# Second product of the first mix in three f16 passes for all eight units, with the halves made by ScalarE, GpSimd and VectorE

## The chip, the cores and the metric

One Trainium2 chip, all 8 of its cores. Each core runs the same program on its own data and none waits for another. The metric is the device time of one execution in microseconds (us), which is the time of the slowest core. Cores 0 to 3 lie on one die, cores 4 to 7 on the other.

## The reference

The input is x of shape (2, 1024, 128). Six blocks follow each other, each reading a layer norm of x and adding to x: a gated mixture of eight experts ("MoE"), a causal attention, the same MoE again, a two-expert mixture ("mix"), a second attention, the mix again. The change lies in the first mix only. Cut to what matters:

```python
def _L1_ffn_ref(x, W1, b1, W2, b2, ln_gamma, ln_beta, Wr, br):
    h = layernorm(x) * ln_gamma + ln_beta
    probs = softmax(h @ Wr + br)                     # 8 experts, 7 of them equal
    W1s, W2s = clean and perturbed weights           # so 2 different experts
    act = gelu(x @ W1s[e] + b1s[e])                  # first product, 128 -> 512
    y = act @ W2s[e] + b2s[e]                        # second product, 512 -> 128
    return sum_e probs[e] * y                        # x = x + 0.5 * this
```

The perturbed weights depend on order statistics of the clean ones, which earlier stages search for.

## The kernel before

Each core holds 1024 tokens as 8 tiles of 128. A mix has 8 units: 2 experts of 4 quarters each, a quarter being 128 of the 512 hidden columns. For unit n the kernel computes "hidden n" (first product on TensorE, three f16 passes, 6 matmuls of 512 columns), "act n" (ScalarE applies the gelu, PSUM to the f32 buffer `fh`, a ring of 3), and "output n" (second product on TensorE, f32 `fh` as the stationary operand, f32 weights `m2f` or `m2p` moving, accumulated over the four quarters of an expert in PSUM). VectorE then multiplies an expert's sum by its gate weight and adds it to x ("combine").

Order on TensorE (`ffn_tensor`): hidden 0, hidden 1, then for each n hidden n+2 and output n. Between them lie small pieces of the gate: after hidden 3 the transposes of the second layer norm (L1416), after hidden 4 the logits (L1423), after hidden 6 the transposes of the gate weights (L658), and after output 5 the bias product (L672). The last two units are interleaved by token halves: output 6 first half, output 7 first half, output 6 second half, output 7 second half. Then come 26 matmuls whose result nobody reads (L344), which keep TensorE busy while VectorE normalises.

Each engine runs its own queue in program order. VectorE, before it enters the loop over units, computes the second layer norm of the mix (`norm_vector` with `n2`, L318 to L338), which feeds the gate. ScalarE runs act n in order, with two steps of the gate after act 2 (`features`, L1434) and after act 3 (`probs`, L1439, which changes the function table before and after). GpSimd first computes the perturbed weights (`perturb_gpsimd`, L1379 to L1395), then splits the weights of the second attention into f16 halves (`attn1_weights_gpsimd`, L1530 and L1532): WQ, WK, WV and PJ, one after the other through one f32 buffer, so that SyncE loads the next (`attn1_weights_sync`) only when the split of the one before it is done. GpSimd then waits for the end of the mix.

In the two MoE stages some units already run their second product in three f16 passes ("halved" units: `halve_scalar` makes the high half on ScalarE, `halve_unit` the low half on GpSimd, `three` issues the passes). The rings `fH` and `fL` of halves have 2 slots.

Of the kernel before, what the change touches and what calls it, by code (L numbers as in the profile page):

```python
# [17 lines left out]
F16 = mybir.dt.float16  # L18
# [8 lines left out]
D = 128  # L27
# [81 lines left out]
def build(nc, a):  # L109
    with ExitStack() as ctx:  # L110
# [6 lines left out]
        def sems(prefix, names, **more):  # L117
            return record(**{n: sem(f"{prefix}_{n}") for n in names.split()}, **more)
# [105 lines left out]
        HB = 3  # L224
        WCUT = DFF + FC // 2 * D
        HALVED = [n_ for n_ in range(FC * HALVED_EXPERTS) if n_ % 2]

        def cut_at(e):
# [3 lines left out]
                    ("u2", TOK, F32), ("hT", TOK, F32), ("t0", DFF, F32), ("t1", DFF, F32),  # L232
                    ("hH", 2 * TOK, F16), ("hL", 2 * TOK, F16)])
        fH, fL = (v.rearrange("p (s n) -> p s n", s=2) for v in (ff.hH, ff.hL))
# [145 lines left out]
        def ffn_sems(k):  # L380
            names = "h1 act y x hi lo"
            bias = dict(gT=bsem.gT, gTs=bsem.gTs, b2=bsem.b2, xb=bsem.xb, c0=NCH * k)
            return sems(f"f{k}", names, **bias)
# [57 lines left out]
        def split_second(pool, e):  # L441
# [4 lines left out]
            nc.gpsimd.tensor_tensor(lo, wf[:, e % 2, DFF:WCUT], hi, ALU.subtract).then_inc(split.lo2, 1)  # L446

        def halve_unit(pool, f, n):
# [8 lines left out]
        def halve_scalar(act, f, n):  # L457

            i = HALVED.index(n)
            act.wait_ge(f.act, n + 1)  # L460
            if i >= 2:
                act.wait_ge(f.y, NCH * (HALVED[i - 2] + 1))
            nc.scalar.activation(fH[:, i % 2, :], fh[:, n % HB, :], ACT.Copy).then_inc(f.hi, 1)  # L463
# [21 lines left out]
        def ffn_tensor(pe, f, ne, n_, weights, bias, search=None, gate=(), ready=None):  # L485
# [22 lines left out]
            def outputs(n, chunks=range(tk.chunks)):  # L508
# [3 lines left out]
                if ne == E1 and n == FC:  # L512
                    pe.wait_ge(ptb.w, 4)
                halved = ne == E0 and n in HALVED
                w = slice(q * D, (q + 1) * D)
                if ne == E0 and e < HALVED_EXPERTS:
                    w = slice(DFF + q // 2 * D, DFF + (q // 2 + 1) * D) if halved else slice(q // 2 * D, (q // 2 + 1) * D)
                for c in chunks:
                    if halved:
                        pe.wait_ge(f.lo, NCH * HALVED.index(n) + c + 1)  # L520
                        if c == 0:
                            pe.wait_ge(split.lo2, e + 1)
                    elif c == 0:
                        pe.wait_ge(f.act, n + 1)
# [3 lines left out]
                    for t in range(tk.per_chunk):  # L528
                        r = slice((c * tk.per_chunk + t) * P, (c * tk.per_chunk + t + 1) * P)
                        first, past = q == 0 and t == 0, q == FC - 1 and t == tk.per_chunk - 1  # L530
                        if halved:
                            h = HALVED.index(n) % 2
                            m = three(pe, b[:, t * D:(t + 1) * D], (fH[:, h, r], fL[:, h, r]),
                                      (wh[:, w], wl[:, w]), False, past, skip=True)
                        else:
# [28 lines left out]
        def ffn_scalar(act, f, ne, tk, func, b1, weighted_bias, gate=(), search=None):  # L564
# [4 lines left out]
            for n in range(ne * FC):  # L569
# [6 lines left out]
                nc.scalar.activation(dst, pre, func, bias=bias).then_inc(f.act, 1)  # L576
                if ne == E0 and n in HALVED:
                    halve_scalar(act, f, n)
                if 2 <= n < 2 + len(gate):
# [14 lines left out]
        def ffn_vector(dve, f, ne, tk, xs, bias, search=None, gate=(None, None), last_step=None, few=False):  # L594
# [746 lines left out]

        ptb = sems("ptb", "chain b1 w hi lo scaled")

# [734 lines left out]
        def _(pool):  # L2078
# [207 lines left out]
```

## Time and profile before

| | us |
|---|---|
| median of 3 runs (553.3 to 555.79) | 553.93 |
| the profiled execution's own time | 560.16 |
| its span, on its slowest core (core 7) | 558.4 |
| spans of all cores | 542.4 to 558.4 |
| TensorE busy on core 7, share of the span | 498.4, 89% |
| VectorE, ScalarE, GpSimd busy | 360.4, 324.2, 185.5 |

The first mix runs on core 7 from about 401.5 to 438.6 us of the span and on core 0 from about 405.8 to 438.2. Times in the rows are counted from the start of each core's span; "idle before" in brackets is the time that the engine stood still ahead of the row, and what ended it.

### The profile page before, as it was taken

To read this page: it belongs to the slowest core of one execution; us is meant where nothing else is said; L and a number is where in the kernel's file an instruction comes from. 1 tells how busy PE (TensorE), PEld (TensorE's weight loads), DVE (VectorE), ACT (ScalarE), POOL (GpSimd) and SP (SyncE) were. 2 spreads that over 40 slices of the span, in tenths; PEclk is the share of its full clock that TensorE was granted. 3 is DMA by queue.
4 is the path that set the end of the run, shared out by engine and by line. 5 is a ranking of instruction groups with operands and counts; after the bars stand their busy time and mean duration, and the time that the engine had idled before them with its cause. 6 is when DMAs were issued, how large, how long until landed. Compare 5 with 4: busy or idle time off the path is not lost.

```text
span 558.4 us, 10892 instructions; the slowest of 8 cores (542.4 to 558.4 us)
## 1 busy us (share of the span) xinstructions
PE 498.4 (89%) x4289; PEld 315.7 (57%) x4289; DVE 360.4 (65%) x978; ACT 324.2 (58%) x463; POOL 185.5 (33%) x235
## 2 busy tenths in 40 slices
PE   7999999987768788798889998999999977799986
PEld 4677776853222323232357776778587634467755
DVE  5966867576977787851178679631831777777553
ACT  3777687514475665647539877763253045848724
POOL 5655547200012222212103424359440127245400
PEclk9899999999995999967999999999977876878877
DMA  7622323110000000000000211000130022211000
GB/s 162 213 89 78 104 74 114 38 39 2 1 0 1 1 1 1 2 1 1 2 1 0 71 35 48 2 11 1 33 73 0 1 56 58 54 35 30 2 1 9
DMA packets 12244, 20.24 MB, mean 36 GB/s; under 512 B 3225, under 2 KB 6690, under 8 KB 12066
## 3 DMA queue, kind: packets, MB, share of 16 engines
q1 hardware_dynamic: 12194, 19.55, 12.6%
q8 instruction: 34, 0.56, 0.4%
q14 instruction: 16, 0.13, 0.1%
HBM read 12.04 MB, written 4.33 MB: 29 GB/s over the span
## 4 chain that ended last, share of the span: by engine, by line
PE 70%; DVE 15%; ACT 9%; issue 3%; DMA 1%; SPq 1%; ACTq 0%; DVEq 0%
PE psum L536 16%; PE psum L295 9%; PE psum L296 8%; PE psum L297 8%; PE psum L961 7%; ACT arena L1069 4%; PE psum L916 3%; PE psum L941 2%; DVE mx L1134 2%; DVE x L612 2%; DVE mx L1892 2%; PE psum L344 2%; PE psum L1613 1%; PE psum L1585 1%; PE psum L672 1%
## 5 line engine op out<-in xcount | busy, mean ns | idle before, releaser
L576 ACT ACTIVATE arena<-psum,b 128x1024 f32<-128x1024 f32 (+1 forms) x80 | 82.9, 1041 | 34.3 <-PE psum L297 33.8
L1134 DVE TENSOR_REDUCE mx<-psum 128x8 f32<-128x1024 f32 x72 | 85.5, 1219 | 23.5 <-PE psum L941 18.3
L1069 ACT ACTIVATE arena<-psum 128x1024 f32<-128x1024 f32 x72 | 71.5, 1025 | 36.9 <-PE psum L916 36.6
L454 POOL TENSOR_TENSOR arena<-arena 128x512 f16<-128x512 f32 x48 | 54.8, 1162 | 100.3 <-ACT arena L463 100.3
L536 PE MATMUL psum<-ws,arena 128*128 128x128 f32 x640 | 79.2, 278 | 4.0 <-DVE x L612 4.0
L536 PEld LDWEIGHTS psum<-ws,arena 128*128 128x128 f32 x640 | 76.2, 192 | 8.8 <-issue 5.9
L1111 POOL TENSOR_SCALAR_AFFINE_SELECT arena<-arena 128x256 f32<-128x256 f32 x64 | 26.0, 406 | 146.5 <-ACT arena L1069 146.5
L612 DVE SCALAR_TENSOR_TENSOR x<-psum,gw,x 128x128 f32<-128x128 f32 x144 | 39.1, 341 | 31.3 <-PE psum L536 25.9
L295 PE MATMUL psum<-uH,ws 128*128 128x512 f16 x128 | 49.2, 384 | 0.2 <-ACT arena L576 0.2
L296 PE MATMUL psum<-uH,ws 128*128 128x512 f16 x128 | 49.2, 385 | 0.0
L297 PE MATMUL psum<-uL,ws 128*128 128x512 f16 x128 | 49.0, 383 | 0.0
L961 PE MATMUL psum<-arena 128*32 128x384 f32 (+3 forms) x480 | 42.9, 471 | 0.0
L941 PE MATMUL psum<-arena 32*128 32x128 f16 (+2 forms) x336 | 28.9, 273 | 13.2 <-ACT arena L1069 10.8
L344 PE MATMUL psum<-identb 128*128 128x512 bf16 x140 | 35.7, 415 | 3.0 <-POOL maskt L2088 3.0
L916 PE MATMUL psum<-arena 32*128 32x512 f16 (+3 forms) x192 | 30.4, 362 | 5.3 <-ACT arena L1069 2.6
L1797 ACT ACTIVATE arena<-psum 128x512 f32<-128x512 f32 x36 | 21.6, 599 | 23.2 <-PE psum L1616 23.1
L295 PE MATMUL psum<-ws,arena 128*128 128x128 f16 x192 | 33.4, 219 | 0.0
L297 PE MATMUL psum<-ws,arena 128*128 128x128 f16 x192 | 33.4, 219 | 0.0
L296 PE MATMUL psum<-ws,arena 128*128 128x128 f16 x192 | 33.4, 219 | 0.0
L368 ACT ACTIVATE uH<-psum 128x512 f16<-128x512 f32 (+1 forms) x11 | 6.4, 578 | 45.5 <-PE psum L353 45.5
L1257 ACT ACTIVATE miss<-m2a,edge 128x512 f16<-128x512 uint16 x32 | 22.7, 712 | 14.9 <-DVE edge L1292 14.8
L1257 ACT ACTIVATE miss<-key_in,edge 128x512 f16<-128x512 uint16 x32 | 22.7, 711 | 11.2 <-DVE edge L1292 11.1
(314 smaller groups left out, 1119.4 us busy)
## 6 DMA issues: line engine op xcount, KB each, us to landing
kept<-ws SPq DMA_DIRECT2D x8, 512.0 KB, 3.5
ws<-kept SPq DMA_DIRECT2D x8, 512.0 KB, 3.6
arena<-arena SPq DMA_DIRECT2D x24, 128.0 KB, 2.3
arena<-in_W SPq DMA_DIRECT2D x6, 384.0 KB, 6.1
arena<-in_PJ SPq DMA_DIRECT2D x2, 512.0 KB, 6.4
ws<-in_W SPq DMA_DIRECT2D x6, 128.0 KB, 6.1
x<-in_x SPq DMA_DIRECT2D x2, 256.0 KB, 3.8
arena<-in_W SPq DMA_DIRECT2D x2, 256.0 KB, 4.8
```

The source lines that it names most:

```text
L295: pe.matmul(out, lH, rH, start=start, stop=False, skip_group_check=skip)
L296: pe.matmul(out, lL, rH, start=False, stop=False, skip_group_check=skip)
L297: return pe.matmul(out, lH, rL, start=False, stop=stop, skip_group_check=skip)
L344: nc.tensor.matmul(bank[1], identb[:, :], identb[:, :].unsqueeze(1).to_broadcast([P, TPC, P]), start=True, stop=True)
L454: nc.gpsimd.tensor_tensor(fL[:, i % 2, r], fh[:, n % HB, r], fH[:, i % 2, r], ALU.subtract).then_inc(f.lo, 1)
L536: m = nc.tensor.matmul(b[:, t * D:(t + 1) * D], fh[:, n % HB, r], wo[:, w], start=first, stop=past, skip_group_check=True)
L576: nc.scalar.activation(dst, pre, func, bias=bias).then_inc(f.act, 1)
L612: m = nc.vector.scalar_tensor_tensor(out=xs[:, tt, :], in0=out_bank(e, c, tk)[:, t * D:(t + 1) * D], scalar=gw[:, e, tt:tt + 1], in1=xs[:, ...
L916: m = nc.tensor.matmul(o_[:, at:at + w_], k0[r, g, kt * P:(kt + 1) * P], q0[r, g, q:q + w_], start=True, stop=True)
L961: m = nc.tensor.matmul(bank[6 + qc][32 * j:32 * j + 32, q:q + w_], v0[:, kt, HG * g + j, :], probs_of(g, j // 2, h)[:, j % 2, c:c + w_], s ...
L1069: nc.scalar.activation(probs_of(g, hp, h).rearrange("p j n -> p (j n)"), slot0("s", v), ACT.Exp, scale=float(DH0) ** -0.5).then_inc(n.exp, 1)
L1134: nc.vector.reduce_max(mx0[:, b % 2, :, at:at + 3 * step + 1:step], o_.rearrange("p (j s n) -> p j s n", j=2, n=P), AX_X).then_inc(n.mxd, 1)
```

## The change

All eight units of the first mix become halved units. The f32 second-product weights of both experts are split into f16 halves `m2H` and `m2L` in the arena (`mix_seconds`, on GpSimd: expert 0 ahead of the perturbation, expert 1 behind it). After each act n ScalarE writes the high half of the activations (`halve_scalar`, one more 128x1024 instruction per unit). The low half is made by GpSimd for units 1, 2, 3 and 7 and by VectorE for units 0, 4, 5 and 6 (`mix_lows`, two 128x512 instructions per unit). Output n waits for the low half of its tokens, and issues three f16 matmuls a tile instead of one f32 matmul. The second mix is not changed.

```diff
+        MIX_HALVED = list(range(FC * E1))
+        MIX_ON_POOL = (1, 2, 3, 7)
...
+        def low_ready(f, ne, n):
+
+            if ne == E0:
+                return f.lo, NCH * HALVED.index(n)
+            on_pool = n in MIX_ON_POOL
+            made = [v for v in MIX_HALVED if (v in MIX_ON_POOL) == on_pool]
+            return (f.lo if on_pool else f.lod), NCH * made.index(n)
+
+        def mix_lows(eng, f, n):
+
+            on_pool = n in MIX_ON_POOL
+            (eng.wait_ge)(f.hi, n + 1)
+            for c in range(NCH):
+                r = EVERY.columns(c)
+                if on_pool:
+                    nc.gpsimd.tensor_tensor(fL[:, n % 2, r], fh[:, n % HB, r], fH[:, n % 2, r],
+                                            ALU.subtract).then_inc(f.lo, 1)
+                else:
+                    nc.vector.tensor_tensor(fL[:, n % 2, r], fh[:, n % HB, r], fH[:, n % 2, r],
+                                            ALU.subtract).then_inc(f.lod, 1)
+
+        def mix_seconds(pool, k):
+
+            nc.gpsimd.tensor_copy(m2H[:, k, :], (m2f, m2p)[k][:, :]).then_inc(ptb.hi2, 1)
+            pool.wait_ge(ptb.hi2, k + 1)
+            nc.gpsimd.tensor_tensor(m2L[:, k, :], (m2f, m2p)[k][:, :], m2H[:, k, :], ALU.subtract).then_inc(ptb.lo2, 1)
...
-            i = HALVED.index(n)
+            i = units.index(n)
             act.wait_ge(f.act, n + 1)
             if i >= 2:
-                act.wait_ge(f.y, NCH * (HALVED[i - 2] + 1))
+                act.wait_ge(f.y, NCH * (units[i - 2] + 1))
             nc.scalar.activation(fH[:, i % 2, :], fh[:, n % HB, :], ACT.Copy).then_inc(f.hi, 1)
...
                     if halved:
-                        pe.wait_ge(f.lo, NCH * HALVED.index(n) + c + 1)
-                        if c == 0:
+                        sem_, made = low_ready(f, ne, n)
+                        pe.wait_ge(sem_, made + c + 1)
+                        if c == 0 and ne == E1:
+                            pe.wait_ge(ptb.lo2, e + 1)
+                        elif c == 0:
                             pe.wait_ge(split.lo2, e + 1)
...
+                            halves_ = (wh[:, w], wl[:, w]) if ne == E0 else (m2H[:, e, w], m2L[:, e, w])
+                            m = three(pe, b[:, t * D:(t + 1) * D], (fH[:, h, r], fL[:, h, r]), halves_,
+                                      first, past, skip=True)
...
             for n in range(units):
+                if ne == E1 and n in halved_units(ne, tk) and n not in MIX_ON_POOL:
+                    mix_lows(dve, f, n)
...
             for n_ in HALVED:
                 halve_unit(pool, moe[1].f, n_)
+            mix_seconds(pool, 0)
             ffn_gpsimd(pool)
+            pool.wait_ge(ptb.w, 4)
+            mix_seconds(pool, 1)
+            for n_ in MIX_ON_POOL[:-1]:
+                mix_lows(pool, mix[0].f, n_)
             attn1_weights_gpsimd(pool, tn1, (mix[0].n2.u, mix[0].n2.u0 + T))
+            mix_lows(pool, mix[0].f, MIX_ON_POOL[-1])
             pool.wait_ge(*done[4])
```

GpSimd's queue at the end of the second MoE and in the first mix, before: the last step of the perturbation, the four splits, and then the clearing for the second attention, which waits for the end of the mix.

```order
L1391 TENSOR_TENSOR m2p<-m2f,arena 128x512 [waits ptb_chain]
L1530 CAST arena<-arena 128x256 [waits t1_wload]
L1532 TENSOR_TENSOR arena<-arena 128x256 [waits t1_whi]
L1530 CAST arena<-arena 128x256 [waits t1_wload]
L1532 TENSOR_TENSOR arena<-arena 128x256 [waits t1_whi]
L1530 CAST arena<-arena 128x256 [waits t1_wload]
L1532 TENSOR_TENSOR arena<-arena 128x256 [waits t1_whi]
L1530 CAST arena<-arena 128x2048 [waits norm_u,t1_wload]
L1532 TENSOR_TENSOR arena<-arena 128x2048 [waits t1_whi]
L1818 MEMSET arena 64x1024 [waits f2_x]
```

The same queue in the change, from the low halves of unit 3 on (L470 makes a low half, and `f2_hi` counts ScalarE's high halves).

```order
L470 TENSOR_TENSOR arena<-arena 128x512 [waits f2_hi]
L470 TENSOR_TENSOR arena<-arena 128x512
L1570 CAST arena<-arena 128x256 [waits t1_wload]
L1572 TENSOR_TENSOR arena<-arena 128x256 [waits t1_whi]
L1570 CAST arena<-arena 128x256 [waits t1_wload]
L1572 TENSOR_TENSOR arena<-arena 128x256 [waits t1_whi]
L1570 CAST arena<-arena 128x256 [waits t1_wload]
L1572 TENSOR_TENSOR arena<-arena 128x256 [waits t1_whi]
L1570 CAST arena<-arena 128x2048 [waits norm_u,t1_wload]
L1572 TENSOR_TENSOR arena<-arena 128x2048 [waits t1_whi]
L470 TENSOR_TENSOR arena<-arena 128x512 [waits f2_hi]
L470 TENSOR_TENSOR arena<-arena 128x512
```

The four splits now stand behind the low halves of unit 3, and the low halves of unit 7 behind the four splits.

VectorE's queue in the change where the mix begins (L342 is the last step of the second layer norm, L473 makes a low half, L1490 begins the gate).

```order
L342 TENSOR_SCALAR arena<-u,mv,nrm 128x128 [waits chain]
L342 TENSOR_SCALAR arena<-u,mv,nrm 128x128 x7
L473 TENSOR_TENSOR arena<-arena 128x512 [waits f2_hi]
L473 TENSOR_TENSOR arena<-arena 128x512
L1490 TENSOR_TENSOR ga<-psum,br 128x64 [waits m0_z]
```

Before, L338 (the same step) was followed by the gate at once; now the low halves of unit 0 stand between, behind the whole second layer norm.

TensorE's queue in the change at the first half of output 7 (three f16 passes a tile; the first row waits for GpSimd's count `f2_lo` and for the split weights).

```order
L299 MATMUL psum<-arena 128x128 [waits ptb_lo2,f2_lo]
L300 MATMUL psum<-arena 128x128
L301 MATMUL psum<-arena 128x128
L299 MATMUL psum<-arena 128x128
L300 MATMUL psum<-arena 128x128
```

Before, one f32 matmul a tile stood here, which waited for act 7 alone.

## Rows read from the trace of the kernel before

**Rows 1.** Spans of cores and their mean granted TensorE clock.

```profile
core 0: 551.5 us, clock 0.934
core 4: 545.6 us, clock 0.953
core 7: 558.4 us, clock 0.906
```

**Rows 2.** Timeline, TensorE, core 0: start, duration, engine, line, operation, count.

```profile
410.11 1.95 PE L536 MATMUL psum<-m2f,arena 128*128 128x128 f32 x16
...
411.89 0.38 PE L295 MATMUL psum<-uH,m1H 128*128 128x512 f16 x1
...
413.19 1.04 PE L1416 MATMUL psum<-ident,arena 128*128 128x128 f32 x8
...
430.92 2.05 PE L672 MATMUL psum<-b,gT 2*128 2x128 f32 x16
432.90 5.47 PE L536 MATMUL psum<-m2p,arena 128*128 128x128 f32 x32
438.20 5.77 PE L344 MATMUL psum<-identb 128*128 128x512 bf16 x26
```

**Rows 3.** Timeline, TensorE, core 7, second MoE: a halved unit, then an f32 unit.

```profile
357.69 0.22 PE L295 MATMUL psum<-ws,arena 128*128 128x128 f16 x1
...
359.03 0.38 PE L295 MATMUL psum<-uH,ws 128*128 128x512 f16 x1
...
372.30 1.95 PE L536 MATMUL psum<-ws,arena 128*128 128x128 f32 x16
374.09 0.38 PE L295 MATMUL psum<-uH,ws 128*128 128x512 f16 x1
```

**Rows 4.** Timeline, VectorE, core 0: last step of the second norm.

```profile
410.73 2.14 DVE L338 TENSOR_SCALAR arena<-u,mv,nrm 128x128 f32<-128x128 f32 x8
```

**Rows 5.** Timeline, ScalarE, core 0: gate features, then act 3.

```profile
413.82 1.45 ACT L1434 ACTIVATE arena<-psum,bet,gam 128x512 f32<-128x512 f32 x2 [2.40 <-PE psum L1416]
415.16 1.11 ACT L576 ACTIVATE arena<-psum,b 128x1024 f32<-128x1024 f32 x1
```

**Rows 6.** Timeline, GpSimd, core 0: the four splits of attention weights.

```profile
398.86 0.40 POOL L1530 CAST arena<-arena 128x256 f16<-128x256 f32 x1
...
402.14 0.40 POOL L1530 CAST arena<-arena 128x256 f16<-128x256 f32 x1 [2.13 <-DMA arena<-in_WK]
...
405.55 0.40 POOL L1530 CAST arena<-arena 128x256 f16<-128x256 f32 x1 [2.26 <-DMA arena<-in_WV]
...
414.28 1.89 POOL L1530 CAST arena<-arena 128x2048 f16<-128x2048 f32 x1 [7.58 <-DMA arena<-in_PJ]
416.25 4.07 POOL L1532 TENSOR_TENSOR arena<-arena 128x2048 f16<-128x2048 f32 x1
```

**Rows 7.** Groups by line and shape, whole span, core 7: count, busy us, mean ns.

```profile
L454 POOL TENSOR_TENSOR arena<-arena 128x512 f16<-128x512 f32 x48 | 54.8, 1162 | 100.3 <-ACT arena L463 100.3
L463 ACT ACTIVATE arena<-arena 128x1024 f16<-128x1024 f32 x24 | 25.4, 1057 | 0.8
L437 POOL CAST ws<-arena 128x512 f16<-128x512 f32 x6 | 3.7, 611 | 0.5 <-DMA arena<-in_W 0.5
```

**Rows 8.** One line's durations (ns, min/median/max): VectorE, second attention.

```profile
L1904 DVE TENSOR_TENSOR arena<-arena x18: 669/692/1600, 474.4 to 528.1; 128x512 f16<-128x512 f32 x18
```

**Rows 9.** Timeline, GpSimd, core 7: first step of the perturbation.

```profile
371.07 0.24 POOL L1379 TENSOR_SCALAR arena<-fewer 128x4 f32<-128x4 f32 x1 [2.62 <-DVE thr L1303]
```

**Rows 10.** Timeline, TensorE, core 7, first mix: output 0, and the end.

```profile
405.89 1.97 PE L536 MATMUL psum<-m2f,arena 128*128 128x128 f32 x16
...
438.60 7.00 PE L344 MATMUL psum<-identb 128*128 128x512 bf16 x26
```

**Rows 11.** Timeline, TensorE, core 4: outputs 6 and 7.

```profile
427.16 3.84 PE L536 MATMUL psum<-m2p,arena 128*128 128x128 f32 x32
```

**Rows 12.** Stretches of core 7: busy of five engines, granted clock, DMA share, GB/s.

```profile
430.00:435.00 5.00, 5.00 (x37) 4.71 (x36) 1.37 (x2) 1.01 (x1) 0.00 (x0) 0.81 0.00 0
...
460.00:465.00 5.00, 1.70 (x7) 0.63 (x6) 3.87 (x7) 0.06 (x1) 0.92 (x2) 0.50 0.22 52
...
470.00:475.00 5.00, 5.00 (x61) 3.31 (x59) 3.96 (x10) 3.56 (x8) 4.94 (x6) 0.81 0.01 3
```

More of the change, by code:

```diff
@@ L232, in build @@
                     ("u2", TOK, F32), ("hT", TOK, F32), ("t0", DFF, F32), ("t1", DFF, F32),
-                    ("hH", 2 * TOK, F16), ("hL", 2 * TOK, F16)])
+                    ("hH", 2 * TOK, F16), ("hL", 2 * TOK, F16),
+                    ("m2H", E1 * FC * D, F16), ("m2L", E1 * FC * D, F16)])
+        m2H, m2L = (v.rearrange("p (e n) -> p e n", e=E1) for v in (ff.m2H, ff.m2L))
         fH, fL = (v.rearrange("p (s n) -> p s n", s=2) for v in (ff.hH, ff.hL))
@@ L380, in ffn_sems @@
         def ffn_sems(k):
-            names = "h1 act y x hi lo"
+            names = "h1 act y x hi lo lod"
             bias = dict(gT=bsem.gT, gTs=bsem.gTs, b2=bsem.b2, xb=bsem.xb, c0=NCH * k)
@@ L446, in split_second, with halved_units @@
             nc.gpsimd.tensor_tensor(lo, wf[:, e % 2, DFF:WCUT], hi, ALU.subtract).then_inc(split.lo2, 1)
+        def halved_units(ne, tk):
+            return HALVED if ne == E0 else MIX_HALVED if tk.chunks == NCH else []
+        def low_ready(f, ne, n):
[19 more added lines that the diff above has]
+            nc.gpsimd.tensor_tensor(m2L[:, k, :], (m2f, m2p)[k][:, :], m2H[:, k, :], ALU.subtract).then_inc(ptb.lo2, 1)
         def halve_unit(pool, f, n):
@@ L455, in halve_unit, with halve_scalar @@
                                         ALU.subtract).then_inc(f.lo, 1)
-        def halve_scalar(act, f, n):
-            i = HALVED.index(n)
+        def halve_scalar(act, f, n, units):
+            i = units.index(n)
             act.wait_ge(f.act, n + 1)
             if i >= 2:
-                act.wait_ge(f.y, NCH * (HALVED[i - 2] + 1))
+                act.wait_ge(f.y, NCH * (units[i - 2] + 1))
             nc.scalar.activation(fH[:, i % 2, :], fh[:, n % HB, :], ACT.Copy).then_inc(f.hi, 1)
@@ L513, in outputs @@
                     pe.wait_ge(ptb.w, 4)
-                halved = ne == E0 and n in HALVED
+                halved = n in halved_units(ne, tk)
                 w = slice(q * D, (q + 1) * D)
@@ L531, in outputs @@
                         if halved:
-                            h = HALVED.index(n) % 2
-                            m = three(pe, b[:, t * D:(t + 1) * D], (fH[:, h, r], fL[:, h, r]),
-                                      (wh[:, w], wl[:, w]), False, past, skip=True)
+                            h = halved_units(ne, tk).index(n) % 2
+                            halves_ = (wh[:, w], wl[:, w]) if ne == E0 else (m2H[:, e, w], m2L[:, e, w])
+                            m = three(pe, b[:, t * D:(t + 1) * D], (fH[:, h, r], fL[:, h, r]), halves_,
+                                      first, past, skip=True)
                         else:
@@ L576, in ffn_scalar @@
                 nc.scalar.activation(dst, pre, func, bias=bias).then_inc(f.act, 1)
-                if ne == E0 and n in HALVED:
-                    halve_scalar(act, f, n)
+                if n in halved_units(ne, tk):
+                    halve_scalar(act, f, n, halved_units(ne, tk))
                 if 2 <= n < 2 + len(gate):
@@ L1340, in build @@
         SEARCH = [(0, 17), (17, ROUNDS)]
-        ptb = sems("ptb", "chain b1 w hi lo scaled")
+        ptb = sems("ptb", "chain b1 w hi lo scaled hi2 lo2")
         def scale_gpsimd(pool):
```

## Prediction

> **What bounds the kernel now.** I looked at the cores first [rows 1]. None waits for another, so the time is that of the slowest. The profiled execution (560.16) is slower than the median of the runs (553.93), because core 7 was at a granted clock of 0.906. Core 0, without that, needs 551.5, and with the 1.76 us that lie around the span (560.16 less 558.4) that is 553.3, the lowest of the three runs. So I make the sum on core 0 and correct it for core 7 afterwards.
>
> Then the chain of waits and TensorE's timeline through the first mix. The chain there is TensorE almost alone. On core 0 it goes from output 0 at 410.11 to the matmuls that keep it busy, at 438.20 [rows 2], without a pause: 28.1 us. In this stage a shorter second product is worth something, and anything that makes TensorE wait costs its full length. Behind it nothing absorbs a delay: VectorE combines, normalises, and the second attention starts.
>
> **What the change removes.** The second MoE has both forms side by side at full clock [rows 3]. A halved unit takes from 357.69 to 359.03, 1.34 us for 24 f16 passes (56 ns each). An f32 unit takes from 372.30 to 374.09, 1.79. That is 0.45 a unit, and 8 units give 3.6 us, if TensorE waits nowhere.
>
> **What it adds, beside other work.** On ScalarE, eight copies at 1.06 us each [rows 7]; act and copy together are 2.2 us, against at least 2.6 us of TensorE per unit (1.30 for a hidden [rows 2] and 1.34), so ScalarE follows, and I cost these copies only where they stand on the path. On GpSimd, the split of the clean weights, 0.61 + 1.16 = 1.8 us [rows 7], fits into the 2.62 us that GpSimd stood still ahead of the perturbation, waiting for the end of the search [rows 9]: nothing. If that cover were gone, the perturbation would end up to 1.8 us later, and its result m2p is needed only by output 4. The split of the perturbed weights, again 1.8 us, ends far ahead of output 4: nothing. Low halves of units 4, 5 and 6 on VectorE can each hold up output 4 (unit 4's stand ahead of the first combine, which output 4 waits for) by about two instructions, 1.4 us [rows 8]; this lies beside the longer wait below and costs nothing there.
>
> **The wait at the front.** Output 0 needs unit 0's low half, and VectorE makes it behind the whole second layer norm. On core 0 that norm ends at 410.73 + 2.14 = 412.87 [rows 4]. One low half of this shape took 0.67 to 1.60 us on VectorE, median 0.69 [rows 8]; I take the median, as most rows are near it. So output 0 starts at about 413.6 instead of 410.11 [rows 2]: TensorE stands 3.5 us, which is all of the 3.6 that the passes save. Behind it in its queue are hidden 3 and the transposes of the gate, for which ScalarE's features and act 3 wait.
>
> **The wait at the end.** GpSimd's queue is now: low halves of units 1, 2, 3, then the four splits of attention weights, then the low halves of unit 7. The splits are a long chain, since each load starts when the split before it is done. Today it runs from 398.86 to 416.25 + 4.07 = 420.32 [rows 6], 21.5 us, of which 2.13 + 2.26 + 7.58 = 12.0 are waits for loads; it lies out of the way, since nothing needs it before the attention. In the change it starts after unit 3's low half, and output 7 waits for its end. On core 0:
>
> - Output 0 from 413.6, 1.34 [rows 3], then hidden 3, 411.89 to 413.19 = 1.30 [rows 2]: the gate's transposes start at 416.25.
> - Today act 3 ends 415.16 + 1.11 = 416.27 [rows 5], 3.1 us behind the start of the transposes at 413.19 [rows 2]; then at 419.3. Unit 2's copy is done by 416.0 and doesn't delay it.
> - Unit 3's copy, 1.06 [rows 7]: 420.4. Its two low halves on GpSimd, 2 x 1.16 [rows 7]: 422.75.
> - The splits, 21.5: 444.2. First low half of unit 7, 1.16: 445.4. Output 7 begins there.
> - Left are output 7 first half, output 6 second half, output 7 second half: 36 passes. At 56 ns [rows 3] that is 2.0 us; at half the clock 4.0. TensorE will have stood for about 10 us before them. On core 7, where it was busy only 1.70 of 5 us while it waited for a transfer, the granted clock was 0.50, which is 1.2 GHz [rows 12]; and core 0 needed 5.47 us for outputs 6 and 7 where core 4 needed 3.84, behind the bias product of 2 rows [rows 2, 11]. So I take 4.0 and keep 2.0 as a bound. End at 449.4.
>
> Today the same point is 438.20 [rows 2]: core 0 loses 11.2 us, or 9.2 if the clock holds. The Trainium skill, page "TensorE: Matmul & The Clock Gate", section "What's actually happening", says that the throttled clock is the default and that activity releases it; the rows of core 7 agree, and by it the sum is the one taken.
>
> **Core 7.** Its granted clock was 0.81 from the start of this stage on [rows 12], and the same stretch took from 405.89 to 438.60, 32.7 us [rows 10], 4.6 more than on core 0. The new path has few TensorE steps (1.34 + 1.30 + 4.0 and the 1.0 of the transposes), which 0.81 stretches by under 1 us (estimated from 1.34 / 0.81), so core 7 loses about 11.2 - 4.6 + 1 = 7.6. A core at full clock in this stage that has no half clock behind the bias product today, as core 4 [rows 11], gains nothing back and loses 11.2 + 1.6 = 12.8 (5.47 less 3.84 is 1.6).
>
> **The sum.** For the median, 553.93, I take core 0's loss, as its span is the one that fits that time: 553.93 + 11.2 = 565.1, said as 565. By the profiled execution's own time it is 560.16 + 7.6 = 567.8 on core 7. The bounds: 553.93 + 7.6 less the 2.0 of the clock = 559.5 below; above, 553.93 + 12.8 = 566.7, and with half a clock behind the front wait too (output 0 and hidden 3 twice as long, +2.6) 569.3.
>
> **Rivals.**
>
> *GpSimd is through in time* (ends on the other side). Mechanism: the splits of the attention weights end before output 7 is due, and only the front wait remains. Core 0 then loses 3.5 at the front and up to 1.4 at output 4, and saves 3.6: 553.93 + 1.3 = 555.2, no change that a measurement of this kernel tells (it takes about 0.5%, 2.8 us). It would be faster only if the front wait were gone as well. It decides when unit 7's low half is ready by about 434.8 (today's 432.90 [rows 2], the 1.3, and output 6's first half), so the chain of 21.5 us would have to shrink by 10.6, almost all of its 12.0 us of waiting. For: these waits are for loads, and a load can be quicker. Against: each row names the load as what ended the wait, and the loads still start one after another. 0.05.
>
> *The pause frees the clock.* If standing still lifted core 7's 0.81, it would run the rest like core 4 of its die, 558.4 - 545.6 = 12.8 us faster [rows 1], and core 0 would be the slowest: 551.5 + 11.2 + 1.76 = 564.5 against 560.16 in the profiled execution, +4.3, so 553.93 + 4.3 = 558.2. The Trainium skill, page "TensorE: Matmul & The Clock Gate", section "Seeing it yourself", tells of a current limit that holds the clock down while the load lasts. Against: between 460 and 465 core 7's TensorE waited, and at 470 to 475 the clock was 0.81 again [rows 12]. 0.06.
>
> *More than the sum.* The half clock follows the front wait too and lasts into the stage behind, or loads are slower beside other cores: 569 to 573. Core 7's [rows 12] half clock returned to 0.81 within 10 us, so it is short. 0.07.
>
> *The passes are all that counts* (no wait shows): 553.93 - 3.6 = 550.3. Against it stands the order of VectorE's queue. 0.02.
>
> **Chances.** The forecast, +7 to +15 us, has 0.80; the rivals have the above. Likeliest 565, range 559 to 570, which leaves out the rivals on the quicker side and the upper part of the third. Faster by over 0.5%: 0.02. Within 0.5% (551.2 to 556.7): 0.05. Slower: 0.93.
>
> **What would show it.** In the profile of the changed kernel: an idle time of 3 to 4 us ahead of the first f16 pass of output 0, released by VectorE; an idle time of 8 to 12 us ahead of output 7, released by GpSimd's low half; GpSimd's rows with the wait of 7 to 8 us for PJ inside the mix; a halved unit of 1.3 to 1.4 us at full clock; a granted clock near 0.5 for the last passes. The prediction is wrong if unit 3's low half is made much before 420 on core 0, if the loads take less than a third of what they take today, or if another core state than that of the three runs sets the slowest core.

## The result and the profile after

The change makes the kernel slower: 571.12 us median against 553.93, ratio 1.0278, 95% interval 1.0224 to 1.0332. That is 15.4 us by the ratio, where 11.1 were forecast; 571.12 lies 6.1 above the forecast and 1.1 above its range. The ratio leaves out one run of the change, of 594.21 us, in which one die ran at a lower clock. By it the time is 569.3, just inside the range, and 15.4 is just above the +7 to +15 that had a chance of 0.80. The profiled execution took 570.55 us.

The spans show that no single core is to blame: all are longer than the 542 to 552 of the undisturbed cores before [rows 1]. Two cores of the changed kernel (span, mean granted clock):

```profile
core 0: 561.0 us, clock 0.941
core 6: 568.7 us, clock 0.924
```

To find the stage, I cut each core's TensorE timeline at the first matmul of hidden 0 and at the matmuls that keep it busy behind the mix. In the text below "the stage" is the first mix cut this way. Ranges are over cores; before, cores 6 and 7, at 0.81, are left out.

| us | before | after |
|---|---|---|
| second MoE | 110.3 to 110.4 | 110.2 |
| first mix | 30.8 to 32.4 (core 0: 32.4) | 46.6 to 49.5 (core 0: 47.2) |
| second attention | 97.9 to 100.0 | 97.9 to 101.2 |
| second mix | 14.7 to 15.0 | 14.3 to 15.0 |

Of these stages only the first mix got clearly longer. What comes ahead of the second MoE differs from core to core by as much as 8 us in both kernels (287.1 to 295.3 us before, 287.2 to 295.5 after); on core 0 it happened to be 7.6 shorter, so that core's span grew by 9.5 only. TensorE's timeline on core 0 after the change (start, duration, engine, line, operation, count, and in brackets the idle time before and what ended it; L299 to L301 are the three passes), to be held against [rows 2]:

```profile
397.96 0.38 PE L299 MATMUL psum<-uH,m1H 128*128 128x512 f16 x1 [0.48 <-DVE uL L379]
...
407.45 0.29 PE L299 MATMUL psum<-arena 128*128 128x128 f16 x1 [5.00 <-DVE arena L473]
...
409.98 0.63 PE L299 MATMUL psum<-uH,m1H 128*128 128x512 f16 x1
...
412.54 1.26 PE L1456 MATMUL psum<-ident,arena 128*128 128x128 f32 x8
...
425.90 0.22 PE L299 MATMUL psum<-arena 128*128 128x128 f16 x1 [1.42 <-DVE x L650]
...
430.33 2.05 PE L712 MATMUL psum<-b,gT 2*128 2x128 f32 x16
...
441.36 0.29 PE L299 MATMUL psum<-arena 128*128 128x128 f16 x1 [8.20 <-POOL arena L470]
...
445.17 1.06 PE L348 MATMUL psum<-identb 128*128 128x512 bf16 x2
```

Two waits stand out: 5.00 us ahead of output 0 (407.45), ended by VectorE's low half, and 8.20 us ahead of output 7 (441.36), ended by GpSimd's. On all eight cores they are 4.99 to 5.00 and 8.2 to 10.6 us. Behind both, the matmuls are long: a pass of 512 columns shows 0.63 us (409.98) where it has 0.38 at full clock (397.96). The granted clock in stretches of 5 us on core 0 says the same (the columns are those of [rows 12]):

```profile
400.00:405.00 5.00, 2.45 (x11) 0.79 (x9) 4.62 (x26) 4.94 (x5) 0.81 (x1) 1.00 0.01 2
405.00:410.00 5.00, 2.55 (x25) 2.56 (x26) 2.99 (x5) 0.12 (x1) 1.45 (x2) 0.62 0.00 0
410.00:415.00 5.00, 5.00 (x41) 3.41 (x40) 0.00 (x0) 2.65 (x4) 2.27 (x2) 0.70 0.00 0
...
435.00:440.00 5.00, 0.00 (x0) 0.00 (x0) 0.00 (x0) 0.00 (x0) 4.92 (x2) 0.50 0.00 0
440.00:445.00 5.00, 3.65 (x35) 3.65 (x36) 2.00 (x8) 0.00 (x0) 2.41 (x3) 0.50 0.00 0
```

At 435 to 440 TensorE does nothing, and GpSimd alone is busy (4.92 of 5 us). What it does there, core 0:

```profile
417.02 2.27 POOL L470 TENSOR_TENSOR arena<-arena 128x512 f16<-128x512 f32 x2 [3.33 <-ACT arena L497]
...
434.16 1.89 POOL L1570 CAST arena<-arena 128x2048 f16<-128x2048 f32 x1 [7.24 <-DMA arena<-in_PJ]
436.13 4.06 POOL L1572 TENSOR_TENSOR arena<-arena 128x2048 f16<-128x2048 f32 x1
440.14 2.27 POOL L470 TENSOR_TENSOR arena<-arena 128x512 f16<-128x512 f32 x2
```

Unit 3's low halves, then the chain of splits with the wait of 7.24 us for PJ's load in it [rows 6], then unit 7's. At the front, VectorE's last step of the second norm is longer than in [rows 4], 3.87 us instead of 2.14, while GpSimd makes unit 1's low halves:

```profile
402.92 3.87 DVE L342 TENSOR_SCALAR arena<-u,mv,nrm 128x128 f32<-128x128 f32 x8
406.71 1.28 DVE L473 TENSOR_TENSOR arena<-arena 128x512 f16<-128x512 f32 x2
```

```profile
404.19 2.27 POOL L470 TENSOR_TENSOR arena<-arena 128x512 f16<-128x512 f32 x2 [10.92 <-ACT arena L497]
```

Six of the eight instructions of that norm step took about 0.34 us, two about 1.2, which is the length of one of GpSimd's subtractions.

So core 0's stage divides as follows, by the starts of the rows:

| part of the stage, core 0, us | before | after | difference | forecast |
|---|---|---|---|---|
| hidden 0 to output 0 | 4.3 | 9.49 | +5.2 | +3.5 |
| output 0 and hidden 3 | 3.08 | 5.09 | +2.0 | -0.4 |
| gate's transposes to the bias product | 17.73 | 17.79 | +0.1 | together |
| bias product to the end | 7.28 | 14.84 | +7.6 | +8.1 |
| sum | 32.4 | 47.2 | +14.8 | +11.2 |

On the six cores compared the stage lost 14.2 to 18.1 us, 15.5 on average, which is about the 15.4 of the ratio.

### The profile page after: what moved, and what is told of

It is laid out like the page before. It is cut to its first block, busy times and chain, and to the rows that moved or that the text cites. A ratio compares the mean times of both kernels' runs of the same rounds, so it can differ in the third digit from the quotient of the medians.

```text
span 568.7 us, 11063 instructions; the slowest of 8 cores (557.5 to 568.7 us)
## 1 busy us (share of the span) xinstructions
PE 488.2 (86%) x4353; PEld 303.6 (53%) x4353; DVE 365.6 (64%) x986; ACT 331.7 (58%) x471; POOL 198.7 (35%) x247
## 4 chain that ended last, share of the span: by engine, by line
PE 61%; DVE 16%; ACT 10%; DMA 5%; issue 4%; POOL 4%; SPq 0%; ACTq 0%; DVEq 0%; POOLq 0%
PE psum L574 12%; PE psum L299 8%; PE psum L301 7%; PE psum L300 7%; PE psum L1001 7%; ACT arena L1109 4%; PE psum L956 3%; DMA arena<-in_W 3%; PE psum L348 2%; PE psum L981 2%; DVE mx L1932 2%; DVE mx L1174 2%; PE psum L987 1%; DVE x L650 1%; DVE miss L1334 1%
## 5 line engine op out<-in xcount | busy, mean ns | idle before, releaser
L299 PE MATMUL psum<-uH,ws 128*128 128x512 f16 x128 | 48.5, 379 | 0.5 <-ACT arena L614 0.5
L301 PE MATMUL psum<-uL,ws 128*128 128x512 f16 x128 | 48.5, 379 | 0.0
L300 PE MATMUL psum<-uH,ws 128*128 128x512 f16 x128 | 48.5, 379 | 0.0
L1001 PE MATMUL psum<-arena 128*32 128x384 f32 (+3 forms) x480 | 44.7, 487 | 0.1
L981 PE MATMUL psum<-arena 32*128 32x128 f16 (+2 forms) x336 | 30.8, 289 | 12.3 <-ACT arena L1109 9.9
L497 ACT ACTIVATE arena<-arena 128x1024 f16<-128x1024 f32 x32 | 33.8, 1057 | 7.0 <-PE psum L301 6.1
L348 PE MATMUL psum<-identb 128*128 128x512 bf16 x140 | 33.8, 399 | 3.0 <-POOL maskt L2128 3.0
L299 PE MATMUL psum<-arena 128*128 128x128 f16 x96 | 19.3, 237 | 18.1 <-POOL arena L470 10.6
L299 PE MATMUL psum<-ws,arena 128*128 128x128 f16 x192 | 33.5, 219 | 0.3 <-POOL arena L488 0.3
L301 PE MATMUL psum<-ws,arena 128*128 128x128 f16 x192 | 33.4, 219 | 0.0
```

Of the source, the lines that this page charges most:

```text
L299: pe.matmul(out, lH, rH, start=start, stop=False, skip_group_check=skip)
L300: pe.matmul(out, lL, rH, start=False, stop=False, skip_group_check=skip)
L301: return pe.matmul(out, lH, rL, start=False, stop=stop, skip_group_check=skip)
L348: nc.tensor.matmul(bank[1], identb[:, :], identb[:, :].unsqueeze(1).to_broadcast([P, TPC, P]), start=True, stop=True)
L1001: m = nc.tensor.matmul(bank[6 + qc][32 * j:32 * j + 32, q:q + w_], v0[:, kt, HG * g + j, :], probs_of(g, j // 2, h)[:, j % 2, c:c + w_], s ...
```

## Experiments

The first four start from the change. The theory was: output 7 waits for the chain of splits; VectorE's norm is stretched by GpSimd; the half clock behind the front wait comes from that wait. The rivals stand in each expectation. Line numbers of the kernels differ by a few.

### 1. Unit 7's low halves on VectorE

```diff
-        MIX_ON_POOL = (1, 2, 3, 7)
+        MIX_ON_POOL = (1, 2, 3)
...
-            mix_lows(pool, mix[0].f, MIX_ON_POOL[-1])
```

> Unit 7's low halves are made by VectorE instead of GpSimd, so nothing of the mix stands behind the four splits of attention weights any more. Stage length is meant on core 0 from the first matmul of hidden 0 to the matmuls that keep TensorE busy: 32.4 us before, 47.2 in the change. Theory (output 7 waits for the end of the chain of splits): the idle time of 8.20 us ahead of output 7 is gone or under 2 us, with it the half clock behind it; the stage takes 36 to 39 us, the kernel 9 to 11 us less than the change, ratio to the kernel before about 1.008. Rival (TensorE would wait there anyway, because act 7 or VectorE's combine is late, or the slower clock is what counts): an idle time of over 4 us stays ahead of output 7, with another releaser, and the stage stays over 42 us.

The stage took 35.8 to 37.2 us, 36.6 on core 0, without any wait ahead of output 7. That settles the end wait. But the ratio was 1.0163 (1.0115 to 1.0211), 564.93 us median: 10.6 us won in the stage, 6 or so in the time. The second attention got longer, 102.4 to 106.6 us. There VectorE begins its norm while GpSimd still subtracts for PJ; first VectorE, then GpSimd, core 0:

```profile
443.86 2.34 DVE L328 TENSOR_SCALAR nrm<-mv 128x8 f32<-128x8 f32 x1
446.24 0.97 DVE L330 TENSOR_SCALAR nrm<-nrm 128x8 int32<-128x8 int32 x1
```

```profile
441.22 4.07 POOL L1572 TENSOR_TENSOR arena<-arena 128x2048 f16<-128x2048 f32 x1
445.23 1.95 POOL L1858 MEMSET arena<- 64x1024 f16 x2
```

The first of these steps takes 0.42 us otherwise and the second 0.17. The first ends at 446.20, behind GpSimd's subtraction (445.29) and with the end of the first of its two clearings (446.17), the second at 447.21, with the end of the other (447.18).

### 2. Three of the four splits ahead of the low halves

(`attn1_weights_gpsimd` now takes as its last argument which of the four weights it splits.)

```diff
+            attn1_weights_gpsimd(pool, tn1, (mix[0].n2.u, mix[0].n2.u0 + T), range(3))
             for n_ in MIX_ON_POOL[:-1]:
                 mix_lows(pool, mix[0].f, n_)
-            attn1_weights_gpsimd(pool, tn1, (mix[0].n2.u, mix[0].n2.u0 + T))
+            attn1_weights_gpsimd(pool, tn1, (mix[0].n2.u, mix[0].n2.u0 + T), (3,))
             mix_lows(pool, mix[0].f, MIX_ON_POOL[-1])
```

> GpSimd makes the splits of WQ, WK and WV ahead of the low halves of units 1 to 3, only PJ's behind them; unit 7's low halves stay last on GpSimd. Theory (it is the length of the chain of splits behind unit 3, 21 us of which 12 are waits for loads started one after another, that output 7 waits for): behind unit 3 there are left only PJ's split of 6 us and a load that has come long before, so the wait ahead of output 7 goes to under 2 us; the stage on core 0 (47.2 in the change) takes 36 to 40 us and the kernel gets 8 to 11 us shorter than the change. Rival (loads are what is slow, wherever they stand): WV's split is late, the low halves of unit 1 or 3 come late, and the wait moves to output 1 or 3: the stage stays over 42 us.

Stage 38.0 to 38.9 us, no wait ahead of output 7, ratio 1.0147 (1.0088 to 1.0206). The chain's length was the cause, not unit 7's place as such. The 2 us more than in experiment 1 have a new wait: TensorE's transposes of the gate weights now stood 1.75 us for VectorE, whose last step of the gate, 0.16 us otherwise, ran beside PJ's subtraction:

```profile
427.77 4.04 DVE L1500 TENSOR_TENSOR gw<-gs 128x8 f32<-128x8 f32 x1
```

```profile
427.71 4.09 POOL L1572 TENSOR_TENSOR arena<-arena 128x2048 f16<-128x2048 f32 x1
```

The second MoE, too, got 1 us longer (111.1 to 111.3 us): the splits of WQ and WK now ran beside VectorE's norm that opens the mix, whose last step took 2.73 us on core 0, where the change has 2.14.

### 3. GpSimd waits for the finished second norm

```diff
+            pool.wait_ge(mix[0].n2.u, mix[0].n2.u0 + T)
             for n_ in MIX_ON_POOL[:-1]:
                 mix_lows(pool, mix[0].f, n_)
```

> GpSimd waits for the finished second layer norm before it makes the low halves of unit 1; nothing else differs from the change. Theory (two subtractions of GpSimd, which run at the same time, stretch VectorE's last step of the norm from 2.14 to 3.87 us): the step is back at 2.1 to 2.3 us on core 0, the idle time ahead of output 0 falls from 5.0 to 3.3 to 3.7 us, the stage from 47.2 to about 45.7, the kernel is about 1.5 us faster than the change. Rival (ScalarE's copies, or the transfers of the attention weights, slow that step): it stays at 3.5 to 3.9 us, and the idle time ahead of output 0 stays at about 5 us.

VectorE's step was back at 2.14 us, and the wait at 3.25:

```profile
404.24 2.14 DVE L342 TENSOR_SCALAR arena<-u,mv,nrm 128x128 f32<-128x128 f32 x8
```

```profile
407.04 0.23 PE L299 MATMUL psum<-arena 128*128 128x128 f16 x1 [3.25 <-DVE arena L473]
...
411.13 1.27 PE L1456 MATMUL psum<-ident,arena 128*128 128x128 f32 x8
```

The stage fell by 2.6 us on core 0, to 44.6, more than the 1.5 expected, because the clock fell later: output 0 and hidden 3 took 4.09 us (407.04 to 411.13) instead of 5.09. At full clock they take 2.64. That the shorter wait is what made it fall later isn't shown: on core 3 of the change they took 4.01 behind a wait of 4.99. Ratio 1.0217 (1.0174 to 1.026).

ScalarE's copies were the same in this run (1.06 us each), and in neither run did loads fall on the step (a DMA share of 0.01 or less), so it is GpSimd that stretches the norm. The Trainium skill, page "SBUF — State Buffer", section "Who interferes with whom", says that VectorE and GpSimd share a pair of ports, which VectorE uses in some of its instructions, that the one to issue first holds it for its whole instruction, and that the other stands still meanwhile. The traces agree: a step of 0.16 us took 4.04 beside a subtraction of 4.09 (experiment 2).

### 4. Unread matmuls in the front wait

```diff
+                        if ne == E1 and n == 0 and c == 0:
+                            for _ in range(22):
+                                nc.tensor.matmul(bank[4], identb[:, :],
+                                                 identb[:, :].unsqueeze(1).to_broadcast([P, TPC, P]),
+                                                 start=True, stop=True)
```

> TensorE runs 22 matmuls of 512 columns, whose result nobody reads, ahead of output 0, in the time in which it waited for unit 0's low half (about 5 us). Theory (output 0 and hidden 3 take twice their time because TensorE stood before them): the granted clock stays at 1.0 there, output 0 takes 1.3 to 1.4 us instead of 2.53 and hidden 3 1.3 instead of 2.56, and the stage on core 0 is 2 to 2.5 us shorter (about 45) if the matmuls end before the low half is there. Rival (the passes are slow there for another reason, operands that are still being written or VectorE's and GpSimd's traffic): output 0 stays at about 2.5 us and the stage at 47.

```profile
401.37 4.91 PE L557 MATMUL psum<-identb 128*128 128x512 bf16 x22
406.54 0.23 PE L299 MATMUL psum<-arena 128*128 128x128 f16 x1 [0.26 <-DVE arena L473]
...
409.19 1.04 PE L1461 MATMUL psum<-ident,arena 128*128 128x128 f32 x8
...
439.26 0.29 PE L299 MATMUL psum<-arena 128*128 128x128 f16 x1 [9.73 <-POOL arena L470]
```

```profile
405.00:410.00 5.00, 4.74 (x44) 3.19 (x43) 2.08 (x4) 1.23 (x2) 1.26 (x2) 1.00 0.00 0
```

Output 0 and hidden 3 took 2.65 us (406.54 to 409.19) at clock 1.0, and 2.65 on every other core: the half clock came from TensorE's standing still. The stage came to 44.5 to 46.8 us; the median of the cores fell from 47.3 to 44.9, as expected. Core 0, at 46.0, gained only half of that: PJ's load was waited for 8.84 us instead of 7.24, and the wait ahead of output 7 was 9.73 instead of 8.20, which is within what the cores of the change show (8.2 to 10.6). Ratio 1.0208 (1.0166 to 1.0251).

### 5. Unit 0 in f32, the low halves placed anew

```diff
-        MIX_HALVED = list(range(FC * E1))
-        MIX_ON_POOL = (1, 2, 3, 7)
+        MIX_HALVED = list(range(1, FC * E1))
+        MIX_ON_POOL = (4, 5, 6, 7)
...
+                if ne == E1 and tk.chunks == NCH and n == 0:
+                    for n_ in MIX_HALVED:
+                        if n_ not in MIX_ON_POOL:
+                            mix_lows(dve, f, n_)
...
+            attn1_weights_gpsimd(pool, tn1, (mix[0].n2.u, mix[0].n2.u0 + T), (0, 1, 2))
             mix_seconds(pool, 1)
+            attn1_weights_gpsimd(pool, tn1, (mix[0].n2.u, mix[0].n2.u0 + T), (3,))
+            for n_ in (4, 5, 6, 7):
+                mix_lows(pool, mix[0].f, n_)
```

> Unit 0 keeps its f32 product, units 1 to 7 have three passes. VectorE makes the low halves of units 1, 2 and 3 between the second norm and the gate, in which it stood still for 6 us before; GpSimd makes all four splits of attention weights first, the split of the perturbed weights in the wait for PJ, and then the low halves of units 4 to 7. Theory (the passes are cheaper, and the whole loss is that low halves stand behind long work in a queue): no idle time of over 1.5 us ahead of any output; seven units save 3.1 us, waits give back up to 1.5; the stage on an undisturbed core takes 29.5 to 31.5 us where the kernel before takes 32.4 (30.8 where its clock held behind the bias product), ratio to before 0.994 to 0.998. Rival (more work on GpSimd beside VectorE's gate and combines stretches these by as much): VectorE's combines go from 2.15 us for eight to over 3, output 4 waits for 3 us or more, the stage takes 33 us or more and the ratio is over 1.0.

Both large waits were gone, but the stage took 31.7 to 32.6 us instead of the 29.5 to 31.5 expected, hardly less than before, at a ratio of 1.0043 (1.0009 to 1.0077). The mechanism was the rival's, at another place (the combines kept their 2.16 us): unit 3's low halves on VectorE met PJ's subtraction, the gate behind them began at 416.78 though its logits had been done at about 413, and act 4 and hidden 6 came late. VectorE, GpSimd and TensorE on core 0:

```profile
411.91 4.94 DVE L474 TENSOR_TENSOR arena<-arena 128x512 f16<-128x512 f32 x2 [2.11 <-ACT arena L498]
```

```profile
411.63 4.07 POOL L1575 TENSOR_TENSOR arena<-arena 128x2048 f16<-128x2048 f32 x1
```

```profile
420.28 0.39 PE L299 MATMUL psum<-uH,m1H 128*128 128x512 f16 x1 [2.46 <-ACT arena L615]
```

### 6. Unit 0's low halves on GpSimd, between two splits

```diff
+            attn1_weights_gpsimd(pool, tn1, (mix[0].n2.u, mix[0].n2.u0 + T), (0,))
+            mix_lows(pool, mix[0].f, 0)
+            attn1_weights_gpsimd(pool, tn1, (mix[0].n2.u, mix[0].n2.u0 + T), (1, 2))
```

(all eight units halved, the rest as in experiment 5)

> As the kernel with unit 0 in f32, but all eight units halved: GpSimd makes unit 0's low halves between the splits of WQ and WK, long before VectorE could. Theory (the front wait is the price of VectorE's queue, not of the low half): output 0 waits about 1 us instead of 5.0; GpSimd's two subtractions stretch VectorE's second norm or what is ahead of it by up to 1.8 us, and the gate's transposes may wait for that by up to 1 us; the stage takes 30 to 32.5 us, ratio 0.994 to 1.000. Rival (a unit 0 in three passes costs the front wait wherever its low half is made): an idle time of 3 us or more ahead of output 0 and a stage of 34 us or more.

The front came out as expected: 0.86 and 0.27 us ahead of the two halves of output 0. The expectation for the stage missed by 6 to 8 us; it took 38.4 to 40.7. GpSimd stood at unit 0's low half for ScalarE's copy, so the splits behind it and the loads of WV and PJ began later, and unit 4's low half stood behind PJ's split:

```profile
426.61 4.06 POOL L1575 TENSOR_TENSOR arena<-arena 128x2048 f16<-128x2048 f32 x1
430.62 4.50 POOL L471 TENSOR_TENSOR arena<-arena 128x512 f16<-128x512 f32 x4
```

```profile
431.87 0.26 PE L299 MATMUL psum<-arena 128*128 128x128 f16 x1 [8.69 <-issue]
```

It is the change's end wait again, now ahead of output 4; the releaser isn't named in the row, but it starts when the first of these four subtractions is done. Ratio 1.0106 (1.008 to 1.0131).

### 7. Unit 0 halved on VectorE behind the norm, as in the change

```diff
+        MIX_HALVED = list(range(FC * E1))
```

(otherwise as in experiment 5)

> As the kernel with unit 0 in f32, but all eight units halved, and VectorE makes unit 0's low halves behind the second norm as in the change, while GpSimd makes no low half at that time. This leaves the front wait alone. Theory: 3.3 to 3.7 us idle ahead of output 0 (the change: 5.0), no wait of over 1.5 us elsewhere, the stage takes 32.5 to 35 us, that is 3 us more than with unit 0 in f32; ratio about 1.002. Rival (the wait is absorbed, since ScalarE or the gate is behind anyway): within 1 us of the kernel with unit 0 in f32.

The wait ahead of output 0 was 3.26 us. The stage, 32.7 to 34.5 us, was only 0.3 longer than experiment 5's on core 0, which looks like the rival, but TensorE lost 3 us in experiment 5 behind unit 3's low halves (0.60 and 2.46) and did not in this kernel. The comparison is inconclusive; experiments 9 and 10 repeat it without that disturbance. Ratio 1.0045 (1.0017 to 1.0072).

### 8. Experiments 1 and 2 together

```diff
-        MIX_ON_POOL = (1, 2, 3, 7)
+        MIX_ON_POOL = (1, 2, 3)
...
+            attn1_weights_gpsimd(pool, tn1, (mix[0].n2.u, mix[0].n2.u0 + T), range(3))
...
+            attn1_weights_gpsimd(pool, tn1, (mix[0].n2.u, mix[0].n2.u0 + T), (3,))
```

> Both earlier edits together: unit 7's low halves on VectorE, and the splits of WQ, WK and WV ahead of the low halves of units 1 to 3, with PJ's behind them. PJ's split then ends before the norm that opens the second attention. With unit 7 on VectorE alone, the first mix got 10.6 us shorter but the second attention, which began beside PJ's split, 4 us longer on core 0 (102.4 from 98.6), and there two small steps of VectorE's norm took 2.34 and 0.97 us where they take 0.42 and 0.17. Theory (GpSimd's split of 4.07 us holds up VectorE's norm): these two steps are back at 0.42 and 0.17 us, the attention at 98 to 100.5 us, the first mix at 36 to 38, the kernel at a ratio of 1.007 to 1.012. Rival (the attention is longer because its weights come later or its clock is lower for another reason): the norm's steps are short, but the attention stays over 102 us.

The norm's two steps were back at 0.42 and 0.17 us and the attention took 98.5 us on core 0 (98.5 to 101.5), so PJ's subtraction was what experiment 1 had given back: on all cores the attention's first matmul came 9.7 us behind the mix, where experiment 1 shows 13.5 to 15.1. The stage took 38.1 us on core 0 (37.9 to 41.3), with the waits of experiment 2 at the gate. Ratio 1.0139 (1.0101 to 1.0178), a little over what was expected; the second MoE was again 1 us longer. Why some cores have 98 us in the attention and others 101, here and in other runs, is open.

### 9. PJ's low half on VectorE, behind the first combine

```diff
+                        if ne == E1 and tk.chunks == NCH:
+                            attn1_weights_vector(dve, tn1)
...
-                nc.gpsimd.tensor_tensor(lo, wf, hi, ALU.subtract).then_inc(n.wlo, 1)
+                if j < 3:
+                    nc.gpsimd.tensor_tensor(lo, wf, hi, ALU.subtract).then_inc(n.wlo, 1)
+
+        def attn1_weights_vector(dve, n):
+
+            dve.wait_ge(n.whi, 4)
+            nc.vector.tensor_tensor(A1.oL, wf1[:, 0:A1.oH.shape[1]], A1.oH, ALU.subtract).then_inc(n.wlo, 1)
```

> As the kernel with unit 0 in f32, except that GpSimd makes only the high half of PJ, and VectorE its low half, behind the first combine, where it stood still for 8.3 us. In the kernel with unit 0 in f32, unit 3's low halves took VectorE 4.94 us instead of 1.3 beside GpSimd's subtraction of PJ (4.07 us), the gate began 3.7 us late, output 3 waited 0.60 and hidden 6 2.46 us. Theory (that one subtraction holds VectorE up, and with it the gate and act 4): unit 3's low halves take 1.3 to 1.4 us, both waits of TensorE fall under 0.5 us and the half clock behind them goes; the stage on core 0 takes 29 to 30.5 us (32.6 in the kernel with unit 0 in f32, 32.4 before), ratio to before 0.995 to 1.000. Rival (act 4 is late anyway, through the two table loads around the gate): a wait of 1.5 us or more stays ahead of hidden 6 and the stage stays over 31.5.

Unit 3's low halves took 1.29 us, the waits ahead of output 3 and hidden 6 were gone, and the stage took 30.0 us on core 0, at clock 1.0 (30.0 to 31.6). Ratio 0.9973 (0.9941 to 1.0004). The holding up showed from the other side: VectorE's subtraction delayed GpSimd's, one of which took 3.20 us instead of 1.16, and the second half of output 4 waited.

```profile
413.38 2.54 DVE L1583 TENSOR_TENSOR arena<-arena 128x2048 f16<-128x2048 f32 x1
```

```profile
416.99 0.23 PE L299 MATMUL psum<-arena 128*128 128x128 f16 x1 [2.28 <-POOL arena L471]
```

### 10. The same with unit 0 halved behind the norm

```diff
-        MIX_HALVED = list(range(1, FC * E1))
+        MIX_HALVED = list(range(FC * E1))
```

> As the kernel with PJ's low half on VectorE, but with all eight units halved, unit 0's low halves on VectorE behind the second norm as in the change. This leaves the front wait as the only one of the change's waits. Theory: 3.3 us idle ahead of output 0, at most 0.45 of it given back by the cheaper unit, part of it made good because the gate is not the bound; the stage is 2 to 3.5 us longer than with unit 0 in f32 (31.5 to 34), ratio 1.000 to 1.005. Rival (the wait at the front only moves one that would come later): under 1 us longer.

34.6 us on core 0 (34.3 to 35.9), 4.6 more than experiment 9 there, over the 2 to 3.5 expected; ratio 1.004 (1.002 to 1.0061). The extra is the clock:

```profile
413.65 0.23 PE L299 MATMUL psum<-arena 128*128 128x128 f16 x1 [3.26 <-DVE arena L474]
...
417.73 1.28 PE L1461 MATMUL psum<-ident,arena 128*128 128x128 f32 x8
```

Output 0 and hidden 3 take 4.08 us, 1.44 more than 2.64. The wait of 3.26, less 0.45 for the passes, plus 1.44 makes 4.25; the other 0.4 is open.

### 11. Units 4 and 5 on VectorE too, then PJ's low half

```diff
-        MIX_ON_POOL = (4, 5, 6, 7)
+        MIX_ON_POOL = (6, 7)
...
+                if ne == E1 and tk.chunks == NCH and n >= FC and n not in MIX_ON_POOL:
+                    mix_lows(dve, f, n)
+                    if n == FC + 1:
+                        attn1_weights_vector(dve, tn1)
```

> As the kernel with PJ's low half on VectorE, but VectorE makes the low halves of units 4 and 5 too, behind the first combine, and PJ's low half behind these; GpSimd makes units 6 and 7 only. In the kernel with PJ's low half on VectorE, that instruction (2.54 us) held up GpSimd's low half of unit 4, and output 4 waited 2.28 us for it. Theory (the two engines hold each other up, so the short work that is due goes first and both kinds to one engine): output 4 waits under 0.5 us, outputs 5 to 7 under 1 us together, the stage takes 28 to 29.5 us on core 0 (30.0 there, 32.4 before), ratio to before 0.990 to 0.997. Rival (output 4 waits for the combine or for act 4 at that place in any case, so that the wait only changes its releaser): the wait ahead of output 4 stays over 1.5 us and the ratio at 0.996 to 1.000.

28.3 us on seven cores, 29.7 on the eighth; one wait is left on core 0:

```profile
424.46 2.05 PE L719 MATMUL psum<-b,gT 2*128 2x128 f32 x16
...
427.63 0.23 PE L299 MATMUL psum<-arena 128*128 128x128 f16 x1 [0.34 <-POOL arena L471]
```

Ratio 0.9942 (0.9913 to 0.9971): this version, with seven units in three passes, is faster than the kernel before by 0.6%, which is little, but the interval lies below 1. Core 0 gained 4.1 us in the stage. Seven units at 0.45 are 3.1, and 1.6 is what core 0 lost before to the half clock behind the bias product [rows 2, 11]; less the 0.34 that makes 4.4, about what was measured.

## Why the prediction was right or wrong

The direction, the stage, both waits and the engines that ended them were as forecast. The sizes at the front were not, and this made the loss larger than the sum.

**The passes** cost what was said: a unit at full clock takes 24 times 56 ns, and in experiment 11 the saving reached the time. The step "TensorE stands 3.5 us, which is all of the 3.6 that the passes save" named the right mechanism, but the wait was longer than the saving.

**The front wait** was mis-sized, 5.0 us instead of 3.5, and so outside the 3 to 4 that were named as a sign. The working placed unit 0's low half behind a norm of 2.14 us [rows 4], a duration from a stretch in which GpSimd was waiting for PJ's load. In the change GpSimd subtracts beside it, and the step takes 3.87; experiment 3 took this away and measured 3.25. The forecast had costed what VectorE gets to do, and not what GpSimd, at the same time, does to it. A warning was in the trace before: the same step of the norm ahead of it had taken 2.86 us on core 0, beside the split of WK:

```profile
402.05 2.86 DVE L338 TENSOR_SCALAR u<-x,mv,nrm 128x128 f32<-128x128 f32 x8
```

**The half clock behind the front wait** was known and left out of the sum: it stood as an upper bound of 2.6 us and was 2.45 (5.09 against 2.64). The sum took the half clock for the tail, behind a wait of about 10 us, and full clock behind one of 3.5, with no row that spoke for a difference. Experiment 4 shows the cause, experiments 3 and 10 that even 3.3 us of standing still cost 1.4 us on core 0 (1.3 to 2.5 over the cores).

**The end wait** came as described: unit 3's low halves, a chain with waits of 2.04, 2.20 and 7.24 us for WK, WV and PJ, unit 7's low half, and a tail of 3.81 us at half clock where 4.0 was taken. Experiments 1 and 2 confirm it from two sides. Because nothing lies between the front and this chain, the 1.65 and 2.45 us went through to the end in full; the chain itself was 0.5 shorter. That is the sum: 11.2 + 1.65 + 2.45 - 0.5 = 14.8.

**Low halves ahead of output 4**: 1.42 us of wait there (425.90), as said, beside the longer wait.

**The rivals.** "More than the sum" is where the time ended, inside its 569 to 573 by the median (571.12) and by the ratio (569.3). The first half of its mechanism came true, the half clock behind the front wait. The second hardly did: the stage behind took 97.9 to 101.2 us where it had taken 97.9 to 100.0, and the loads were no slower on most cores. On core 6, the slowest, WV's was waited for 3.31 us, where the cores before show 1.99 to 2.29. It had 0.07. The stretched norm stands in none of the rivals. That the time by the ratio still lies within the range is in part luck: the upper bound had the half clock at the front, but nothing for the norm, and made up for it with the 12.8 of a core such as core 4. Core 4 itself lost 16.4 us and core 1, which is like it, 18.1. "GpSimd is through in time" failed: the chain with its loads took about as long as before. "The pause frees the clock" isn't what happened to core 7; in the profiled execution no core showed 0.81, before the pause either, so it wasn't tested. The sum for core 7 (+7.6) fell away with that. That sum also had the 0.81 from the start of the stage on; the trace before shows clock 1.00 on core 7 from 401.5 to 407.5.

## What to carry to other kernels

When work goes to an engine beside the bound one, look up what stands ahead of it in that queue, and put a long chain of loads and splits behind short work that is due. Ask too which instructions of VectorE and GpSimd will then overlap, since each holds up the other, here for a whole instruction. The waits of 3.3 us and more cost TensorE their length and then the half clock behind them, and both belong in the sum.

## What the runs showed of the hardware

One subtraction of GpSimd of 4.1 us stretched single steps of VectorE from 0.16 to 4.04 us (experiment 2) and from 0.68 to 4.34 (experiment 5, the longer of unit 3's low halves). An instruction of VectorE that waits isn't always next: in experiment 1 one of 0.42 us ended only with the clearing that GpSimd had queued behind its subtraction. VectorE made the 128x2048 low half in 2.54 us where GpSimd takes 4.07, so the work moved in experiment 9 was cheaper as well as better placed. The half clock followed the waits of 3.3 and 5.0 us ahead of output 0 on every core, and shorter ones on some: the 2.46 us of experiment 5 on six of eight, the 2.28 of experiment 9 on three.
